# Second attention's queries and keys as two float16 parts instead of three bfloat16 parts

### Which function is being tuned?

```python
x  = x + attention0(layernorm(x)) + moe_block0(layernorm(x))     # first layer, 8 experts, one per token
xn = layernorm(x)
# second layer, what the change touches
q = (xn @ Wq.T + bq).reshape(b, s, 16, 8).transpose(0, 2, 1, 3)
k = (xn @ Wk.T + bk).reshape(b, s, 16, 8).transpose(0, 2, 1, 3)
v = (xn @ Wv.T + bv).reshape(b, s, 16, 8).transpose(0, 2, 1, 3)
scores = einsum('bhqd,bhkd->bhqk', q, k) / sqrt(8)
scores = where(causal, -inf, scores)
ctx = einsum('bhqk,bhkd->bhqd', softmax(scores), v)
x = x + (merge_heads(ctx) @ Wo.T + bo) + moe1(xn)                # two of 8 experts per token, SwiGLU, hidden 352
```

### Which lines change?

Queries and keys of the second attention are kept as two float16 parts, as in the first attention. So that both have the same size, setup computes for every feature the norms of its row of Wq and Wk with the biases, takes roots of their ratio (two powers on GpSimd, the rest on VectorE), and the projection applies them as scales. The splitting has two steps instead of four, and a head's stack has 3 slots of 8 rows = 24 rows. The attention still multiplies 48 rows: it loads 24, the rest of the query tile is set to zero once, and the rest of the key tile holds the constant that it was filled with before. Constants of scale, shift and type are now the same for both attentions.

```diff
@@ -54,14 +54,16 @@
 
 
 
-Q_PARTS = ((0, 0, 1), (0, 1, 0, 2, 0, 1))
-K_PARTS = ((0, 1, 0), (0, 0, 1, 0, 2, 1))
-PARTS = (2, 3)
-STACK_T = (F16, BF16)
-KR = 48
-SCALE0 = 64.0
-
-SHIFT = (2.0 ** -15, 1.0)
+Q_PARTS = (0, 0, 1)
+K_PARTS = (0, 1, 0)
+SLOTS = len(Q_PARTS)
+
+STACK_ROWS = (SLOTS * 2 * HD, SLOTS * HD)
+KR = SLOTS * 2 * HD
+SCALE = 64.0
+
+SHIFT = 2.0 ** -15
+TINY = 1e-20
 
 
 (W_QA, W_KA, W_QP, W_KP, W_V0, W_O0, W_MQ, W_MK, W_MV, W_MO, W_Q1, W_K1, W_V1, W_O1) = range(14)
...
@@ -294,6 +298,12 @@
             pool.tensor_copy(k.counted[:, :], k.counted_i[:, :]).then_inc(base_set.sem, 1)
             pool.wait_ge(base_set.sem, 33)
 
+
+            pool.wait_ge(norms_ready.sem, 1)
+            pool.tensor_tensor(norms[:, 1, :], norms[:, 2, :], k.half[:, 0:2], ALU.pow).then_inc(roots_ready.sem, 1)
+            pool.wait_ge(roots_ready.sem, 1)
+            pool.tensor_tensor(norms[:, 0, :], norms[:, 1, :], k.half[:, 0:2], ALU.pow).then_inc(roots_ready.sem, 1)
+
         @block.tensor
         def _(pe):
             pe.wait_ge(ident_ready.sem, 1)
...
@@ -313,9 +323,33 @@
             dve.memset(k.minus[:, :], -1.0).then_inc(scale_ready.sem, 1)
             dve.wait_ge(cols_in.sem, cols_in.done(0))
 
-            dve.tensor_scalar(k.hscale[:, :], k.col[:, C_LS:C_LS + 1], 0.5, float(np.log(SCALE0) - 0.25 * np.log(HD)), ALU.mult,
+            dve.tensor_scalar(k.hscale[:, :], k.col[:, C_LS:C_LS + 1], 0.5, float(np.log(SCALE) - 0.25 * np.log(HD)), ALU.mult,
                               ALU.add).then_inc(scale_ready.sem, 1)
             dve.wait_ge(scale_ready.sem, 2)
+
+
+
+            dve.wait_ge(raw_in[W_Q1].sem, 16)
+            dve.wait_ge(raw_in[W_K1].sem, 16)
+            dve.tensor_tensor(squared[:, :, :], wraw[:, W_Q1:W_K1 + 1, :], wraw[:, W_Q1:W_K1 + 1, :], ALU.mult)\
+               .then_inc(balance_step.sem, 1)
+            dve.wait_ge(balance_step.sem, 1)
+            dve.tensor_reduce(norms[:, 0, :], squared[:, :, :], X_AXIS, ALU.add).then_inc(balance_step.sem, 1)
+            dve.tensor_tensor(norms[:, 1, :], k.col[:, C_Q1:C_K1 + 1], k.col[:, C_Q1:C_K1 + 1], ALU.mult)\
+               .then_inc(balance_step.sem, 1)
+            dve.wait_ge(balance_step.sem, 3)
+            dve.scalar_tensor_tensor(out=norms[:, 2, :], in0=norms[:, 0, :], scalar=TINY, in1=norms[:, 1, :], op0=ALU.add, op1=ALU.add)\
+               .then_inc(norms_ready.sem, 1)
+            dve.wait_ge(roots_ready.sem, 2)
+            dve.reciprocal(norms[:, 1, :], norms[:, 0, :]).then_inc(balance_step.sem, 1)
+            dve.wait_ge(balance_step.sem, 4)
+            for side in range(2):
+                dve.scalar_tensor_tensor(out=k.balance[:, side:side + 1], in0=norms[:, 0, 1 - side:2 - side],
+                                         scalar=SCALE * float(HD) ** -0.25, in1=norms[:, 1, side:side + 1],
+                                         op0=ALU.mult, op1=ALU.mult).then_inc(balance_step.sem, 1)
+            dve.wait_ge(balance_step.sem, 6)
+            dve.tensor_tensor(k.balance[:, 2:3], k.col[:, C_K1:C_K1 + 1], k.balance[:, 1:2], ALU.mult).then_inc(balance_step.sem, 1)
+            dve.wait_ge(balance_step.sem, 7)
 
 
 
...
@@ -921,22 +955,20 @@
 
 def prepare1(nc, k):
 
-    SLOTS = len(Q_PARTS[1])
     DEPTH, FIRST = 2, 4
     with ExitStack() as ctx:
         sb, banks, signal = phase_resources(nc, ctx, "prepare1")
         xn = sb("xn", [P, 2, QT, D])
         xnT = sb("xnT", [P, QT * P])
         vals = sb("vals", [P, 2, S])
-        rest = sb("rest", [P, 2, S])
-        parts = sb("parts", [P, 2, 2, 3, S], BF16)
+        parts = sb("parts", [P, 2, 2, 2, S], F16)
         ps = banks("prep_ps", 3)
         XV, QK = 0, 1
 
         xn_done, x_turned, xT_ready = signal("xn_done"), signal("x_turned"), signal("xT_ready")
         projected, v_proj, v_ready = signal("projected"), signal("v_proj"), signal("v_ready")
         q_done, k_done = signal("q_done"), signal("k_done")
-        high_done, rest_done, mid_done, low_done = signal("high_done"), signal("rest_done"), signal("mid_done"), signal("low_done")
+        high_done, low_done = signal("high_done"), signal("low_done")
         stacked = [signal(f"stacked{i}", 2 * SLOTS, 16) for i in range(2)]
         block = ctx.enter_context(nc.Block())
 
...
@@ -945,10 +977,10 @@
             def step(t):
                 if active(t, DEPTH, B):
                     u = t - DEPTH
-                    for stack, which in ((k.q_stack1, Q_PARTS[1]), (k.k_stack1, K_PARTS[1])):
+                    for stack, which in ((k.q_stack1, Q_PARTS), (k.k_stack1, K_PARTS)):
                         side = 0 if stack is k.q_stack1 else 1
                         for slot in sorted(range(SLOTS), key=lambda s: which[s]):
-                            done = (high_done, mid_done, low_done)[which[slot]]
+                            done = (high_done, low_done)[which[slot]]
                             sp.wait_ge(done.sem, done.done(u))
                             dst = stack[bass.ds(u.n, 1), :, slot * HD:(slot + 1) * HD, :].rearrange("b h d t -> (b h) d t")
                             sp.dma_start(dst, parts[:, u.par, side, which[slot], :]).then_inc(stacked[u.par].sem, 16)
...
@@ -979,8 +1011,9 @@
                     u = t - 1
                     act.wait_ge(projected.sem, projected.done(u))
                     if u.past(1):
-                        act.wait_ge(rest_done.sem, rest_done.done(u - 1))
-                    act.activation(vals[:, 1, :], ps[:, QK + 1, :], ACT.Identity, bias=k.col[:, C_K1:C_K1 + 1]).then_inc(k_done.sem, 1)
+                        act.wait_ge(low_done.sem, low_done.done(u - 1))
+                    act.activation(vals[:, 1, :], ps[:, QK + 1, :], ACT.Identity, bias=k.balance[:, 2:3],
+                                   scale=k.balance[:, 1:2]).then_inc(k_done.sem, 1)
 
             in_steps(act, B, DEPTH, step, 2, FIRST)
 
...
@@ -1008,37 +1041,30 @@
 
         @block.vector
         def _(dve):
-            def split_high(u):
+            def split(u):
+
                 dve.wait_ge(k_done.sem, k_done.done(u))
                 dve.wait_ge(q_done.sem, q_done.done(u))
                 if u.past(2):
                     dve.wait_ge(stacked[u.par].sem, stacked[u.par].done((u - 2).pair))
                 dve.tensor_copy(parts[:, u.par, :, 0, :], vals[:, :, :]).then_inc(high_done.sem, 1)
                 dve.wait_ge(high_done.sem, high_done.done(u))
-                dve.tensor_tensor(rest[:, :, :], vals[:, :, :], parts[:, u.par, :, 0, :], ALU.subtract).then_inc(rest_done.sem, 1)
-
-            def split_rest(u):
-                dve.wait_ge(rest_done.sem, rest_done.done(u))
-                dve.tensor_copy(parts[:, u.par, :, 1, :], rest[:, :, :]).then_inc(mid_done.sem, 1)
-                dve.wait_ge(mid_done.sem, mid_done.done(u))
-                dve.tensor_tensor(parts[:, u.par, :, 2, :], rest[:, :, :], parts[:, u.par, :, 1, :], ALU.subtract).then_inc(low_done.sem, 1)
+                dve.tensor_tensor(parts[:, u.par, :, 1, :], vals[:, :, :], parts[:, u.par, :, 0, :], ALU.subtract).then_inc(low_done.sem, 1)
 
             def step(t):
                 if active(t, 1, B):
                     u = t - 1
                     dve.wait_ge(projected.sem, projected.done(u))
                     if u.past(1):
-                        dve.wait_ge(rest_done.sem, rest_done.done(u - 1))
-                    dve.tensor_scalar(vals[:, 0, :], ps[:, QK, :], k.col[:, C_Q1:C_Q1 + 1], float(HD) ** -0.5, ALU.add, ALU.mult)\
+                        dve.wait_ge(low_done.sem, low_done.done(u - 1))
+                    dve.tensor_scalar(vals[:, 0, :], ps[:, QK, :], k.col[:, C_Q1:C_Q1 + 1], k.balance[:, 0:1], ALU.add, ALU.mult)\
                        .then_inc(q_done.sem, 1)
-                    split_high(u)
+                    split(u)
                 if active(t, 0, B):
                     dve.wait_ge(v_proj.sem, v_proj.done(t))
                     dve.tensor_tensor(k.v_all[:, bass.ds(t.n, 1), :, :].rearrange("p b j d -> p (b j) d"),
                                       ps[:, XV, :].rearrange("p (j d) -> p j d", j=QT), wide(k.row[:, R_V1, :]), ALU.add)\
                        .then_inc(v_ready.sem, 1)
-                if active(t, 1, B):
-                    split_rest(t - 1)
 
             in_steps(dve, B, DEPTH, step, 2, FIRST)
 
...
@@ -1755,17 +1781,14 @@
     MCH, SCH = 5, 5
     stacks = ((k.q_stack, k.k_stack), (k.q_stack1, k.k_stack1))[layer]
     w_o = (W_O0, W_O1)[layer]
-    half_t, shift = STACK_T[layer], SHIFT[layer]
-    ident_half = (k.identh, k.identb)[layer]
-    exp_scale = (SCALE0 ** -2, 1.0)[layer]
     with ExitStack() as ctx:
         sb, banks, signal = phase_resources(nc, ctx, f"attend{layer}")
-        q = sb("q", [P, RING, HP, S], half_t)
-        ks = sb("ks", [P, RING, HP, S], half_t)
+        q = sb("q", [P, RING, HP, S], F16)
+        ks = sb("ks", [P, RING, HP, S], F16)
         moe = sb("moe", [P, (layer + 1) * NT, D])
```

(36 more changed lines are left out.)

### What did one profiled run look like?

One profiled execution on the slowest core, in us unless ns is written; L12 is line 12 of the kernel. 1 busy time (PEld: TensorE's weight loads), 2 busy tenths in 40 slices (PEclk: granted clock), 3 DMA queues, 4 the chain that ended last, 5 costly groups with the idle time before them and its releaser, 6 DMA issues. The chain is left out here.

```text
span 1304.3 us, 27453 instructions
## 1 busy us (share of the span) xinstructions
PE 1001.2 (77%) x8910; PEld 656.7 (50%) x8910; DVE 821.6 (63%) x1601; ACT 671.8 (52%) x1261; POOL 566.4 (43%) x764
## 2 busy tenths in 40 slices
PE   3788664999759888888826461399998799899897
PEld 2455432777644444444415240288887355445453
DVE  2566232667559999999627674033333799889792
ACT  1355353777507777777713320122222377667674
POOL 3376454101114555666632577100000377657575
PEclk9899676999978999999975676699999599989898
DMA  5621142677742222222111088366664222212221
GB/s 165 194 66 42 41 125 69 194 219 207 218 121 65 71 71 73 74 73 74 32 49 33 21 236 237 105 178 189 192 191 130 73 80 79 81 51 77 70 63 30
DMA packets 175911, 142.18 MB, mean 109 GB/s; under 512 B 24976, under 2 KB 159680, under 8 KB 175808
## 3 DMA queue, kind: packets, MB, share of 16 engines
q1 hardware_dynamic: 167936, 127.77, 33.7%
q0 software_dynamic: 6144, 12.60, 3.5%
q10 hardware_dynamic: 1728, 0.46, 0.2%
HBM read 84.12 MB, written 54.00 MB: 106 GB/s over the span
## 5 line engine op out<-in xcount | busy, mean ns | idle before, releaser
L1970 ACT ACTIVATE attend_probs<-attend_attend_ps 128x512 f32<-128x512 f32 x640 | 351.7, 600 | 174.5 <-PE attend_attend_ps L2044 167.2
L2044 PE MATMUL attend_attend_ps<-attend_q,attend_ks 50*128 50x512 f16 (+7 forms) x1024 | 239.7, 311 | 26.8 <-ACT attend_probs L1970 18.1
L1933 POOL TENSOR_SCALAR_AFFINE_SELECT attend_probs<-attend_probs 128x512 f32<-128x512 f32 x256 | 158.3, 635 | 178.9 <-ACT attend_probs L1970 178.0
L2012 PE MATMUL attend_attend_ps<-attend_ks,attend_q 48*128 48x512 f16 (+7 forms) x1024 | 193.1, 320 | 25.6 <-DMA attend_ks<-k_stack 16.4
L2057 PE MATMUL attend_attend_ps<-attend_probs,attend_vals 128*32 128x512 f32 (+3 forms) x2048 | 184.4, 457 | 0.0
L2139 DVE TENSOR_REDUCE attend_neg_max<-attend_attend_ps 128x2 f32<-128x1024 f32 x128 | 155.0, 1211 | 18.0 <-PE attend_attend_ps L2024 17.9
L2024 PE MATMUL attend_attend_ps<-identb,stairs 64*128 64x128 bf16 (+1 forms) x1280 | 145.4, 215 | 0.0
L2044 PEld LDWEIGHTS attend_attend_ps<-attend_q,attend_ks 50*128 50x128 f16 (+1 forms) x1024 | 71.5, 95 | 127.5 <-ACT attend_probs L1970 96.6
L2141 DVE TENSOR_REDUCE attend_neg_max<-attend_attend_ps 128x2 f32<-128x768 f32 x128 | 121.7, 951 | 11.3 <-PE attend_attend_ps L2024 10.9
L1682 DVE TENSOR_TENSOR experts_hidden<-experts_experts_ps,experts_gate 128x512 f32<-128x512 f32 x39 | 27.0, 691 | 145.7 <-ACT experts_gate L1661 145.7
L2024 PEld LDWEIGHTS attend_attend_ps<-identb,stairs 64*128 64x128 bf16 x1280 | 106.7, 101 | 18.2 <-issue 5.9
(11 more groups left out here) (299 smaller groups left out, 1919.6 us busy)
## 6 DMA issues: line engine op xcount, KB each, us to landing
experts_w_in<-in_L_ffn_w_dram SPq DMA_DIRECT2D x78, 176.0 KB, 2.4
attend_q<-q_stack SPq DMA_DIRECT2D x128, 96.0 KB, 2.2
attend_ks<-k_stack SPq DMA_DIRECT2D x128, 96.0 KB, 2.3
sorted<-mix_zeros SPq DMA_DIRECT2D x6, 1024.0 KB, 7.0
q_stack<-middle_parts SPq DMA_DIRECT2D x24, 256.0 KB, 3.4
k_stack<-middle_parts SPq DMA_DIRECT2D x24, 256.0 KB, 3.7
q_stack<-prepare_parts SPq DMA_DIRECT2D x48, 128.0 KB, 2.6
k_stack<-prepare_parts SPq DMA_DIRECT2D x48, 128.0 KB, 2.7
```

Of the source, the lines that this page charges most:

```text
L1933: pool.affine_select(out=block_, in_=block_, compare_op=ALU.is_ge, fill=0.0, base=0, pattern=[[0, GH], [1, P]], channel_multiplier=-1).the ...
L1970: act.activation(probs[:, u.par, 2 * c + side, :], ps[:, PROB + side, :], ACT.Exp, scale=exp_scale)\
L2012: pe.matmul(ps[:, bank + side, col:col + (qt + 1) * P], q[rows(side, KR), g, pair, qt * P:(qt + 1) * P], ks[rows(side, KR), g, pair, 0:(qt ...
L2044: mm = pe.matmul(ps[:, PROB + side, col:col + S - kt * P], ks[rows(side, KM), g, pair, kt * P:(kt + 1) * P], q[rows(side, KM), g, pair, kt ...
```

### What were the times without the change?

| | us |
|---|---|
| measured time, median of 3 | 1299.47 (1298.06 to 1305.6) |
| the profiled execution's own time | 1306.1 |
| its span in the trace | 1304.3 |
| setup | 0 to about 12 |
| routing and preparation | 712 to about 831; first scatter issued at 738.16, last one done at 823.34, last stack store issued at 814.5 |
| second layer's experts | 831 to 1006 |
| second attention | 1009 to 1304 |
| stack stores of the preparation | 96 DMAs of 128 KB, 12.6 MB |
| VectorE over 128x256 float32 | 0.42 |
| scores matmul of 512 columns, 48 rows | 0.407 float16, 0.424 bfloat16 |
| the same of 384 columns | 0.348 float16, 0.355 bfloat16 |

### What was expected?

Setup was taken as bounded by its last engine, the preparation by GpSimd's scatters, the second attention by VectorE's maxima over PSUM. 4.4 - 2.5 + 0.9 = +2.8 us gave 1302 us, range 1294 to 1309, within 1% at 0.90.

### Faster or slower?

Change in run time: +0.65%.

The kernel with the change took 1309.42 us (median of 12 runs, 1303.76 to 1312.89), the kernel before 1299.77 us in the same comparison (12 runs, 1297.13 to 1305.6). The ratio is 1.0065 with a 95% interval of 1.0045 to 1.0084: 8.4 us slower, between 5.8 and 10.9. The forecast was 2.8 us slower. The two profiled executions happen to lie close together (spans 1304.3 and 1304.9 us, executions 1306.1 and 1306.69 us), since the profiled execution of before took longer than any of its timed runs. So times come from the timed runs, and the traces are compared phase by phase. Two phases full of matmuls have differences that are not the change's. The end of the second attention is the other.

What follows compares the result with a forecast made beforehand.

Steps and rivals of the forecast that it cites:

- three terms: Setup's chain +4.4 us, the preparation's scatter pace -2.5 us, the second attention's additional memset +0.9 us; together +2.8 us.
- the chain at 4.4 us: Setup: serial passes, powers and short operations behind VectorE's last operation, 1.3 + 2.3 + 0.8 us with hand-overs, all exposed.
- -2.5 us: Preparation: 64 undisturbed scatters would end 4.7 us earlier; half of the subtractions goes, so 2.5 us gained.
- the step that failed: Preparation: scatters meeting a VectorE subtraction took 1.57 instead of 0.96 us; halving the subtractions was taken to gain 2.5 us.
- some microseconds: Attention's loop turns: shifted code or clock dips could move the time some microseconds either way; not in the sum.
- strongest case for the other side: Preparation: all delayed scatters and their backlog vanish with the stores, 8 us instead of 2.5, giving 1297 us; no separate chance.
- the memset's 0.9: Second attention: the additional memset of the queries ahead of the first load, 0.91 us, costs 0.9 us.
- the second attention would not feel its halved loads: Second attention: bound by VectorE, 65.94 us busy of 70; halved loads are behind the reductions, no gain.
- float16 rows go as fast as bfloat16: Matmuls: they keep their 48 and 50 rows and their columns, and the float16 type costs no speed.
- the stores were not on the path of the preparation: Preparation: stack stores halve from 12.6 to 6.3 MB, but the last is issued at 814.5 while scatters run to 823.3.

### Why was the prediction right in its direction and too small in its size?

The forecast was 1302 us, 2.8 us slower, as the sum of three terms, with a range of 1294 to 1309. Measured were 8.4 us (5.8 to 10.9): a median of 1309.42, 0.4 above the top of the range, or 1307.9 by the ratio on the 1299.47 us from which the forecast started. The main cause of the loss is not one but three delays: a later end of setup, 2.7 us, a longer preparation, 2.9 us, and a first attention in which VectorE is held once more, some 1.6 us.

- Setup's chain of norms and roots ends 3.4 us later than VectorE's last operation there did (14.38 instead of 10.94), and the mixing phase starts at 15.23 instead of 12.50: 2.7 us. The forecast priced the chain at 4.4 us and took all of it as exposed. The place was right, and both parts of the size were off. The two powers took 0.73 and 0.70 us on two columns where 1.10 us on four had been read. And before, something other than VectorE had held the end of setup for some 0.7 us longer (1.71 us from the start of VectorE's last operation to the next phase's first load, now 1.01), which hides as much of the chain. With constant scales in place of the chain the phase started at 12.79 again.
- GpSimd's 64 scatters, which end the preparation, were stretched by 7.5 us instead of 4.5, so the phase took 97.0 instead of 94.1 us. The forecast had -2.5 us. This is the step that failed: it took the stretch as proportional to the number of VectorE's subtractions, and had none that would grow. It depends on how they fall. Before, a round had two copies and two subtractions and its length moved, and only five scatters began early in one of the 16 subtractions and lost 0.6 to 0.7 us. After, a round has one copy and one subtraction right behind it; the copy holds the end of one scatter, which places the start of the next 0.39 us into the subtraction, in all eight rounds, at 0.7 us each. With both steps of the split on ScalarE (a scaled copy in place of the low part), and as many stores as in the changed kernel, the stretch was 0.0, the phase took 89.6 us and the kernel 1.3 us over before (-1.2 to 3.8), instead of 8.4. With the subtraction alone moved the stretch was 0.6 us and the kernel 0.9 us over before (-1.6 to 3.5).
- The first attention, which nothing in the diff names, held VectorE's small SBUF operation for 1.9 us twice instead of once, behind GpSimd's addition. Over the phase's 32 operations of this kind the time above their usual 0.18 us is 11.8 us instead of 10.2: 1.6 us. The chain alone, added to the kernel before, brings it and costs 4.3 us (1.8 to 6.6), of which 2.7 are the later start. With constant scales no operation was held, and the kernel took 6.4 us less than the changed one, of which the start is 2.4. The forecast allowed for "some microseconds" from shifted code or clock at the turns of the loop, but had no term for it. Why the chain shifts these operations by the tenth of a microsecond that decides stays open: a setup of the kernel before made 2.2 us longer by a memset left them as they were.

The three add up to 2.73 + 2.92 + 1.6 = 7.3 us, within the interval of the measurement. With constant scales and the split on ScalarE together, which undoes all three, the kernel was 4.0 us faster than before (2.0 to 6.1). The forecast's strongest case for the other side, that the stretch and a backlog behind it would vanish for 8 us, was too large as well: with the stretch gone the phase was 4.5 us shorter than before and not more, which is all of the stretch that it had. That the measured time lies near the forecast's upper bound owes nothing to its sum: of the three terms one was too high by 1.7 us, one had the wrong sign by 5.4, the memset's 0.9 did not show, and 1.6 were missing.

What was right: that the second attention would not feel its halved loads, since VectorE's reductions over PSUM bound it (65.96 of 70 us busy, as before, at a DMA share of 0.19 instead of 0.27); that float16 rows go as fast as bfloat16 (PE was busy 63.77 of these 70 us, 63.60 before); and that the stores were not on the path of the preparation, whose end is GpSimd's. The additional memset, forecast at 0.9 us, took VectorE 0.48 us, and the first maxima were out 14.29 us into the phase, 14.38 before. It cost nothing that can be seen.

The Trainium skill, page "SBUF — State Buffer", section "SBUF: two separate sides", says that VectorE and GpSimd share one pair of SBUF ports as an exclusive lock, which a VectorE operation with two SBUF inputs takes against a GpSimd operation that reads SBUF, and that whoever starts first keeps it for the whole instruction. The traces show the hold-up in both directions: a scatter ends 0.83 us after the subtraction that it met, and a 0.17 us operation of VectorE took 1.93 us and ended with GpSimd's addition. For indirect DMAs they do not show it for the whole instruction: the same small operation took its usual 0.17 us when it started 0.10 to 0.31 us after a gather of 0.97 us had, and in the kernel before a scatter that began 0.12 us before a subtraction's end kept its 0.96 us. There the measurement decides. The same page, section "Who interferes with whom", infers that a `tensor_tensor` leaves GpSimd's descriptor generation alone. Here, where a scatter takes its row numbers from a table in SBUF, each of the eight that began 0.39 us into the subtraction was 0.7 us late, and moving the subtraction off VectorE took away 6.9 of 7.5 us; for this kind of scatter the measurement decides otherwise.

### What carries over to other kernels?

Before work is taken off an engine, ask what ends the phase in which it lies: here the stores and the splitting were halved while the phase ended with another engine's scatters. Where VectorE works between SBUF tiles beside GpSimd's indirect DMAs, the loss is set by how their starts interlock and not by how much of such work there is; put that work on ScalarE, or let it read PSUM: beside both, the scatters of this kernel kept their 0.96 us. A serial chain in a setup phase that ends in a barrier costs what it adds beyond what ended the phase so far, so compare the gap from the last operation to the barrier's end before pricing it.

### What did the runs show that was not expected?

- Half as many VectorE subtractions and copies stretched GpSimd's scatters more (7.5 us instead of 4.5). Moving the subtraction alone off VectorE took away 6.9 of it.
- The hold-up goes both ways: an operation of VectorE over 128x16 elements took 1.93 us instead of 0.17 when it came 0.39 us after the start of GpSimd's gather instead of 0.28, in a phase that the change had not touched. In all ten traces the border lies between 0.31 and 0.32 us.
- In the first attention that line's operations lost 10.2 us in the kernel before, 11.8 to 11.9 with the chain and 8.4 with constant scales. The kernel before thus already pays for the same collision.
- A subtraction that was under way at a scatter's end did not delay it (start 755.87, length 1.23, in the kernel before, with a scatter from 755.65 to 756.66), while a copy there did, by 0.1 to 0.3 us.
- Instructions that the engines issue while they wait anyway, eight memsets of one column on VectorE and two on GpSimd, still gave a ratio of 1.0023 (1.0003 to 1.0042) with a trace that shows nothing to match it.
